# Products of zeros ahead of the first values and in the matrix engine's gaps of the last pair (graph layers, one core)

## The chip, the cores and the metric

The kernel runs on one core of a Trainium2 chip. The metric is the device time of one launch in microseconds (us). The time before is the median of three runs.

## The reference

The input is x, 32 graphs of 256 nodes with 64 features, and an adjacency matrix of zeros and ones for each. Two graph layers follow one another, each with a residual sum and a layer norm. Cut to what matters:

```python
# layer 0 (principal neighbourhood aggregation)
h_mod[n, m] = concat(x[n], x[m]) @ W_pre + b_pre
mean, var   = weighted by adj / deg;  std = sqrt(relu(var) + eps)
mx, mn      = max and min of h_mod over the neighbours m of n
m           = concat(mean, mx, mn, std)
out         = concat(x, m, m * log_deg / AVG, m * AVG / log_deg) @ W_post + b_post
h           = layernorm(x + out)
# layer 1 (gated graph network)
m   = relu(relu(h @ W1 + b1) @ W2 + b2)
msg = relu(adj @ m)
r, z, n = gates of a GRU from (msg @ W_ih.T + b_ih) and (h @ W_hh.T + b_hh)
y   = layernorm(h + (1 - z) * n + z * h)
```

## The kernel before, in words

The 32 graphs are worked through in 16 pairs (`NPAIR`), two graphs b = 0 and 1 at a time. A pair passes through many small stages, and the pairs overlap: tables written by hand (`POOL_STEPS` and its sisters) give each stage a due time, and `due` sorts the stages of all pairs that are under way by due time modulo 40. That gives each engine one fixed order of instructions. The stages of one pair stretch over up to eight rounds of the loop over `PAIRS`. After the last pair has begun its maxima, nothing new comes in, and its last stages stand alone.

The stages on the matrix engine that matter here, in the order of a pair:

- `V` (`values`, L468 and L470): x times the weights. `SQ` (`neighbour_sums`, L448 and L451): sums over the neighbours. `TP` (L478) and `M` (L490): tables of maxima and matches. `SELECT` (`select_tiles`, L499): picks table rows into `main_ps`, which VectorE folds by maximum (L858). The maximum and minimum over neighbours come out of it.
- `U` (`post`, L539 to L541): the product with W_post. ScalarE evicts it (L720), and GpSimd forms y_h (L1051 to L1080), the root of the variance (L1086, L1088) and h (L1098).
- `HT` (`h_transpose`, L548): four transposes of h, evicted by ScalarE to `mh`. `M1` (L554) and `M2` (L561): the two dense products, each with an eviction (L730, L734). GpSimd splits `m2` into three bf16 parts by two subtractions (L1108). `MSG` (`message`, L574): adj times these parts, twelve bf16 products, evicted at L738. `GB` and `GA` (`gates`, L588 and L589): the products of the gates, evicted at L746 and L747. GpSimd, ScalarE and VectorE then form n, the update and the last layer norm.

`V`, `U`, `HT` and so on write to the two banks of `pool_ps` in turn; each waits until the stage two steps before it has been evicted (`emptied`). `main_ps` has six banks, which `SELECT` alone uses in three slots, and the preparation of the weights once (L596 to L608).

At the start VectorE fills constants and counts up `v_pre`; the matrix engine waits for `v_pre` at READY and for the first five loads (`first_in`). ScalarE issues twelve loads of weights by itself (L835 to L841) before it evicts anything.

Of the kernel before, what the change touches and what calls it, by code (L numbers as in the profile page):

```python
# [9 lines left out]
BF16 = mybir.dt.bfloat16  # L10
# [4 lines left out]
P = 128  # L15
# [13 lines left out]
EPS = 1e-5  # L29
AVG = 4.86  # L30
NPAIR = B // 2
TB = 2 * H


# [29 lines left out]
BANK, OTHER_BANKS = 512, 2  # L64
# [45 lines left out]
PE_STEPS = POOL_STEPS | SELECT_STEPS  # L110
PAIRS = range(0, NPAIR + DEPTH)

# [16 lines left out]
def due(place, j):  # L129

    full = sorted(place, key=lambda n: place[n] % SPAN)
    return [(n, Pair(j - int(place[n] // SPAN))) for n in full if 0 <= j - int(place[n] // SPAN) < NPAIR]

# [10 lines left out]
def pool_step(q, name, b=0, t=0):  # L144

    return POOL_STEP.get(((name, b, t), q.j), -1)


def pool_place(q, n):

    k = pool_step(q, *n)
    return k, k % OTHER_BANKS * BANK, k - OTHER_BANKS
# [13 lines left out]
def through(step):  # L166

    return step + 1
# [23 lines left out]
def first(q, b, t):  # L192

    return b == 0 and t == 0 and q.j == 0


def some(n):

    return n > 0


def build(nc, x_tr, adj_tr, w_pre, b_pre, w_post, b_post, w1, b1, w2, b2, w_ih, b_ih, w_hh, b_hh,
          ident_c, match_c, mbias_c, out):
    ctx = ExitStack()
    with ctx:
        def sb(name, shape, dt=F32):
            return ctx.enter_context(nc.sbuf_tensor(name, shape, dt))

        def sem(name):
            return ctx.enter_context(nc.semaphore(name))  # L210


        ident = sb("ident", [P, P])
        match = sb("match", [P, len(BLOCKS), P], BF16)
        mbias = sb("mbias", [P, 1])
        eps_col = sb("eps_col", [P, 1])
# [40 lines left out]
        m_one = sb("m_one", [P, H])  # L257
        m_half = sb("m_half", [P, TB])
        m_ones = sb("m_ones", [P, TB])
        log_c = sb("log_c", [P, TB])  # L260
        rdeg = sb("rdeg", [P, H])
# [9 lines left out]

        u_p = sb("u_p", [P, TB, 3 * D])
        deg_p = sb("deg_p", [P, TB])
        log_deg = sb("log_deg", [P, TB])
        att = sb("att", [P, TB])
# [26 lines left out]
        main_ps = ctx.enter_context(nc.psum_tensor("main_ps", [P, 3 * 2 * BANK], F32))  # L302
# [7 lines left out]
        adj_ld = [sem(f"adj_ld{i}") for i in range(4)]  # L310
        out_st = sem("out_st")
        v_pre = sem("v_pre")
        t_pre = sem("t_pre")
        a_pre = sem("a_pre")
        filled = sem("filled")
# [59 lines left out]
        def _(sp):  # L375
# [39 lines left out]
            def pair(j):  # L415
                for (name, b, _), q in due(SYNC_STEPS, j):
                    if name == "LOAD_X":
                        load_x(q, b)
                    elif name == "LOAD_ADJ":
                        load_adj(q, b)  # L420
                    elif name == "STORE":
                        store(q)
# [5 lines left out]
            for j in PAIRS[1:]:  # L428
                pair(j)
            sp.wait_ge(out_st, 16 * NPAIR)  # L430


        @block.tensor
        def _(pe):
            def empty(past):
                if some(n := through(past)):
                    pe.wait_ge(emptied, n)

            def neighbour_sums(q, b, c, past):

                pe.wait_ge(emptied, through(later(past, pool_step(q, "V", b))))
                pe.wait_ge(of_pair(adj_ld, q, b), q.j // 2 * 16 + 16)
                pe.wait_ge(narrowed, q(2, b + 1))
                adj_fp, adj_b = of_pair(adj_f, q, b), adj_of(q, b)
                for nh in range(H):
                    r = slice(nh * P, (nh + 1) * P)
                    for half in range(H):
                        pe.matmul(pool_ps[:, c + nh * N:c + nh * N + 2 * D], adj_fp[:, half, r],  # L448
                                  c_sq[b][:, half, :], start=(half == 0), stop=(half == H - 1))
                    for half in range(H):  # L450
                        i = pe.matmul(pool_ps[:, c + nh * N + 2 * D:c + nh * N + 2 * D + 1],  # L451
                                      adj_b[:, half, r], ones_col[:], start=(half == 0), stop=(half == H - 1))
                i.then_inc(filled, 1)

            def ms_transpose(q, b, c, past):
                empty(past)
                pe.wait_ge(stat, q(2 * STATS, b * STATS + STATS))
                pe.wait_ge(std_s, q(2, b + 1))
                for nh in range(H):
                    i = pe.transpose(pool_ps[:, c + nh * P:c + (nh + 1) * P], m_s[:, nh, :], ident[:])  # L460
                i.then_inc(filled, 1)
# [32 lines left out]
            def select_tiles(q, d):  # L494


                def one_group(b, i, u, at):
                    rows, t = slice(PAT * u, PAT * (u + 1)), i % 2
                    return pe.matmul(main_ps[:, at:at + N], tab_t[b][rows, i * P:(i + 1) * P],  # L499
                                     onehot[i // 2][rows, t * N:(t + 1) * N], start=True, stop=True)  # L500

                s0 = q(2 * SLOTS, 2 * d)
                slots = [main_slot(s0), main_slot(s0 + 1)]
                if d == 1 and q.j == 0:
                    pe.wait_ge(v_pre, W_ADDED)

                if some(n := folds_before(s0 - 1)):
                    pe.wait_ge(folded, n)
                if some(n := s0 - 1 - folds_before(s0 - 1)):
                    pe.wait_ge(taken, n)  # L510
                pair_of = [divmod(2 * d + n, SLOTS) for n in range(2)]
                for b, i in pair_of:
                    pe.wait_ge(emptied, through(later(pool_step(q, "M", b, i // 2), pool_step(q, "TP", b, i // 4))))
                (b0, i0), (b1, i1) = pair_of
                if b0 == b1:
                    for b, i in pair_of:
                        for u in range(GT):
                            last = one_group(b, i, u, slots[u // 2] + u % 2 * BANK + i % 2 * N)
                else:

                    for u in range(GT):
                        b, i = pair_of[u // 2]
                        one_group(b, i, u, slots[u // 2] + u % 2 * BANK)
                    pe.drain()
                    for u in range(GT):
                        b, i = pair_of[1 - u // 2]
                        last = one_group(b, i, u, slots[1 - u // 2] + u % 2 * BANK + N)
                last.then_inc(selected, 1)
# [75 lines left out]
            def sum_weights():  # L604

                pe.wait_ge(a_pre, 1)
                pe.wait_ge(v_pre, W_SUMMED)
                pe.matmul(main_ps[0:D + 1, 5 * BANK:5 * BANK + 3 * D], wa_t[:], w_sum[:], start=True, stop=True  # L608
                          ).then_inc(t_pre, 1)

            def pair(j):
                for (name, b, t), q in due(PE_STEPS, j):
                    if name == "SELECT":
                        if first(q, b, t):
                            sum_weights()
                        select_tiles(q, t)
                        continue
                    if name == "TP" and first(q, b, t):
                        turn_weights()
                    _, c, past = pool_place(q, (name, b, t))  # L620
                    if name == "M":
                        match_tiles(q, b, t, c, past)
                    elif name == "SQ":
                        neighbour_sums(q, b, c, past)
                    elif name == "MST":
                        ms_transpose(q, b, c, past)
                    elif name == "V":
                        values(q, b, c, past)
                    elif name == "TP":
                        table_transpose(q, b, 4 * t, c, past)  # L630
                    elif name == "U":
                        post(q, b, c, past)
                    elif name == "HT":
                        h_transpose(q, c, past)
                    elif name == "M1":
                        m1_product(q, c, past)
                    elif name == "M2":
                        m2_product(q, c, past)
                    elif name == "MSG":
                        message(q, c, past)  # L640
                    elif name == "GA":
                        gates(q, c, past, 0)
                    elif name == "GB":
                        gates(q, c, past, 2)

            pe.wait_ge(v_pre, READY)
            pe.wait_ge(first_in, FIRST)
            for j in PAIRS:
                pair(j)
# [350 lines left out]
        def _(pool):  # L1000
# [161 lines left out]
            def pair(j):  # L1162
                for (name, b, i), q in due(GPSIMD_STEPS, j):
# [34 lines left out]
                    elif name == "ROOTO":  # L1198
                        second_root(q)

            pool.wait_ge(v_pre, READY)
            for j in PAIRS:
                pair(j)
# [25 lines left out]
```

## Time and profile before

| | |
|---|---|
| median of 3 runs | 712.49 us (712.02 to 712.8) |
| the profiled execution | 707.14 us, its span 705.2 us |
| matrix engine busy | 623.3 us (88%) |
| VectorE busy | 595.4 us (84%) |
| ScalarE busy | 474.8 us (67%) |
| GpSimd busy | 371.8 us (53%) |
| mean granted clock of the matrix engine | 0.978 |

Times in the profile run from the start of the span. PE is the matrix engine, PEld its weight loads, DVE VectorE, ACT ScalarE, POOL GpSimd. The clock is given as a share of full speed, 2.4 GHz; 0.50 is 1.2 GHz. The time of a group of products in the timeline runs from the first one's start to the last one's modelled end.

### The profile page before, as it was taken

The numbers are of one execution on the slowest core, as the hardware profiler recorded it, in microseconds if no ns is written. First come the engines' busy times: TensorE is split into PE (matmuls) and PEld (weight loads), VectorE is DVE, ScalarE is ACT, GpSimd is POOL, SyncE is SP. The second block draws the span as 40 slices with busy tenths as digits, with TensorE's granted clock in tenths as the row PEclk, the third lists the DMA queues.
The fourth block names the chain that finished last, engine by engine and source line by source line (L and its number), as shares of the span: only waits on it lengthen the run. The fifth ranks groups of instructions, "written<-read, shape, count | busy, mean of one in ns | idle before, by whom it ended". The sixth has DMA issues, their size and how long they took to land.

```text
span 705.2 us, 16569 instructions
## 1 busy us (share of the span) xinstructions
PE 623.3 (88%) x5831; PEld 433.9 (62%) x5831; DVE 595.4 (84%) x687; ACT 474.8 (67%) x944; POOL 371.8 (53%) x676
## 2 busy tenths in 40 slices
PE   4888999999999999999999999999999999998841
PEld 3566666667666666766666676666666666665520
DVE  5889899889898998989899898989988898989700
ACT  2664668777776877777676867777686777867411
POOL 3242536465465556645565665546465654645454
PEclk9999999999999999999999999999999999999956
DMA  3100000000100001010100000010010101000001
GB/s 92 39 21 20 17 4 20 20 20 21 27 20 19 9 21 28 20 27 21 27 2 20 27 21 27 20 29 19 1 27 21 27 21 27 1 9 2 8 0 22
DMA packets 22345, 14.61 MB, mean 21 GB/s; under 512 B 11768, under 2 KB 22138, under 8 KB 22266
## 3 DMA queue, kind: packets, MB, share of 16 engines
q1 hardware_dynamic: 20902, 13.26, 7.0%
q8 instruction: 49, 0.80, 0.5%
q10 hardware_dynamic: 1364, 0.30, 0.2%
q14 instruction: 30, 0.25, 0.1%
HBM read 11.46 MB, written 2.10 MB: 19 GB/s over the span
## 4 chain that ended last, share of the span: by engine, by line
PE 66%; DVE 22%; ACT 5%; issue 4%; POOL 2%; ACTq 1%; DVEq 0%; POOLq 0%
PE main_ps L499 25%; DVE ext L858 21%; PE pool_ps L478 6%; PE pool_ps L490 5%; PE pool_ps L588 4%; PE pool_ps L539 4%; PE pool_ps L574 4%; PE pool_ps L448 3%; PE pool_ps L541 3%; PE pool_ps L540 3%; PE pool_ps L554 2%; PE pool_ps L561 2%; PE pool_ps L468 1%; ACT onehot L704 1%; PE pool_ps L548 1%
## 5 line engine op out<-in xcount | busy, mean ns | idle before, releaser
L858 DVE TENSOR_TENSOR ext<-main_ps,ext 128x1024 f32<-128x1024 f32 x384 | 469.9, 1224 | 62.0 <-PE main_ps L499 50.0
L499 PE MATMUL main_ps<-onehot,tab_t 32*128 32x256 f32 x3328 | 243.6, 403 | 15.4 <-DVE ext L858 11.4
L499 PEld LDWEIGHTS main_ps<-onehot,tab_t 32*128 32x128 f32 x3328 | 149.6, 184 | 79.3 <-DVE ext L858 42.4
L704 ACT ACTIVATE onehot<-pool_ps,mbias 128x512 f32<-128x512 f32 (+1 forms) x224 | 143.1, 654 | 37.2 <-PE pool_ps L490 36.9
L478 PE MATMUL pool_ps<-ident,table 128*128 128x128 f32 x416 | 72.7, 288 | 20.8 <-ACT n_parts L747 10.9
L490 PE MATMUL pool_ps<-adjt_all,match 128*128 128x256 bf16 x448 | 83.5, 279 | 8.5 <-ACT onehot L704 3.9
L655 ACT ACTIVATE tab_t<-pool_ps 128x512 f32<-128x512 f32 (+1 forms) x128 | 65.8, 521 | 35.2 <-PE pool_ps L478 35.1
L478 PEld LDWEIGHTS pool_ps<-ident,table 128*128 128x128 f32 x416 | 46.2, 141 | 54.7 <-ACT onehot L704 19.0
L870 DVE TENSOR_TENSOR table<-table,c_val 128x104 f32<-128x104 f32 (+3 forms) x128 | 75.0, 586 | 5.2 <-ACT c_val L655 4.5
L490 PEld LDWEIGHTS pool_ps<-adjt_all,match 128*128 128x128 bf16 x448 | 30.2, 98 | 50.1 <-issue 20.7
L1133 POOL TENSOR_TENSOR r_h<-n_parts,rz 128x256 f32<-128x256 f32 x16 | 11.8, 739 | 83.9 <-ACT n_parts L747 83.9
L720 ACT ACTIVATE u_p<-pool_ps 128x384 f32<-128x384 f32 x32 | 15.7, 492 | 58.8 <-PE pool_ps L541 58.8
L448 PE MATMUL pool_ps<-c_sq,adj_f 128*128 128x128 f32 x256 | 42.0, 302 | 2.9 <-ACT a_tok L655 2.9
L1039 POOL TENSOR_TENSOR adjt_all<-adj_f,zero 128x512 bf16<-128x512 f32 x32 | 34.3, 1070 | 18.3 <-DMA adj_f<-in_adj_tr 18.3
L448 PEld LDWEIGHTS pool_ps<-c_sq,adj_f 128*128 128x128 f32 x256 | 34.2, 194 | 9.3 <-ACT a_tok L655 8.2
L668 ACT ACT_TABLE_LOAD x30 | 38.5, 1283 | 0.5
L588 PE MATMUL pool_ps<-w_gru,mh 128*128 128x256 f32 x128 | 38.0, 393 | 0.7 <-ACT mh L738 0.7
L1108 POOL TENSOR_TENSOR m_r<-m 128x256 f32<-128x256 f32 x16 | 9.8, 614 | 51.4 <-PE pool_ps L490 36.7
L539 PE MATMUL pool_ps<-w_ext,ext_r 128*128 128x192 f32 x128 | 34.7, 352 | 1.7 <-DVE ext_r L884 1.7
L655 ACT ACTIVATE ext<-main_ps 128x1024 f32<-128x1024 f32 x32 | 33.0, 1030 | 2.9 <-PE main_ps L499 2.9
L541 PE MATMUL pool_ps<-w_x,x_t 65*128 65x192 f32 x128 | 31.7, 329 | 0.0
L540 PE MATMUL pool_ps<-w_ms,ms_t 128*128 128x192 f32 x128 | 31.6, 328 | 0.0
(131 smaller groups left out, 995.5 us busy)
## 6 DMA issues: line engine op xcount, KB each, us to landing
adj_f<-in_adj_tr SPq DMA_DIRECT2D x32, 256.0 KB, 3.0
x_t<-in_x_tr SPq DMA_DIRECT2D x32, 64.0 KB, 2.1
out<-y_out SPq DMA_DIRECT2D x16, 128.0 KB, 2.9
match<-in_match SPq DMA_DIRECT2D x1, 448.0 KB, 4.5
w_ext<-in_w_post ACTq DMA_DIRECT2D x2, 48.0 KB
w_ms<-in_w_post ACTq DMA_DIRECT2D x2, 48.0 KB
ident<-in_ident SPq DMA_DIRECT2D x1, 64.0 KB
w_sum<-in_w_post ACTq DMA_DIRECT2D x1, 48.0 KB
```

The costliest lines, as they stand in the source:

```text
L448: pe.matmul(pool_ps[:, c + nh * N:c + nh * N + 2 * D], adj_fp[:, half, r], c_sq[b][:, half, :], start=(half == 0), stop=(half == H - 1))
L478: i = pe.transpose(pool_ps[:, c + (t - t0) * P:c + (t - t0 + 1) * P], table[b][:, GT * t:GT * (t + 1), :].rearrange("p g c -> p (g c)"), i ...
L490: last = pe.matmul(pool_ps[:, c + (t % 2) * N:c + (t % 2 + 1) * N], match[:, i, :], adj_of(q, b)[:, half, :], start=(n == 0), stop=(n == l ...
L499: return pe.matmul(main_ps[:, at:at + N], tab_t[b][rows, i * P:(i + 1) * P], onehot[i // 2][rows, t * N:(t + 1) * N], start=True, stop=True)
L539: pe.matmul(o, ext_r[:, r], w_ext[:], start=True, stop=False)
L540: pe.matmul(o, ms_t[b][:, r], w_ms[:], start=False, stop=False)
L541: i = pe.matmul(o, of_pair(x_t, q, b)[:, r], w_x[:], start=False, stop=True)
L588: pe.matmul(o, mh[:, (t0 + t) * P:(t0 + t + 1) * P], w_gru[:], start=True, stop=False)
L655: return act.activation(o, i, ACT.Copy)
L704: act.activation(onehot[d][:, 0:n], pool_ps[:, c:c + n], ACT.Relu, bias=mbias[:]).then_inc(emptied, 1)
L858: dve.tensor_tensor(ext[b][:], main_ps[:, c:c + 2 * BANK], ext[b][:], ALU.max).then_inc(folded, 1)
L870: dve.tensor_tensor(table[b][:, :, n:2 * n], table[b][:, :, 0:n], v, ALU.max).then_inc(tabled, 1)
```

## The change

A tile `idle` of 128x512 bf16 is set to zero by GpSimd as its first instruction, and a semaphore tells the matrix engine. The matrix engine then multiplies this tile with itself, 512 columns at a time, into the first bank of `main_ps`, which nobody reads before `SELECT` writes it anew: eleven times before its first wait, and in the last pair (q.j = 15) 30 times before `HT`, 2 before `M1`, 2 before `M2`, 7 before `MSG` and 2 before `GB`. These products stand in the engine's order right behind the stage before and ahead of the waits of the stage named.

```diff
+IDLE_AT_FIRST = 11
+IDLE_BEFORE = {'HT': 30, 'M1': 2, 'M2': 2, 'MSG': 7, 'GB': 2}
...
+        idle = sb("idle", [P, BANK], BF16)
...
+        idle_s = sem("idle_s")
...
+            def idle_products(n):
+
+                for _ in range(n):
+                    pe.matmul(main_ps[:, 0:BANK], idle[:, 0:P], idle[:], start=True, stop=True)
+
...
                     _, c, past = pool_place(q, (name, b, t))
+                    if q.j == NPAIR - 1 and name in IDLE_BEFORE:
+                        idle_products(IDLE_BEFORE[name])
                     if name == "M":
...
+            pe.wait_ge(idle_s, 1)
+            idle_products(IDLE_AT_FIRST)
             pe.wait_ge(v_pre, READY)
             pe.wait_ge(first_in, FIRST)
...
+            pool.memset(idle[:], 0.0).then_inc(idle_s, 1)
             pool.wait_ge(v_pre, READY)
```

## Rows read from the trace of the kernel before

**Rows 1.** The page: busy time, share of the span and instructions of each engine.

```profile
PE 623.3 (88%) x5831; PEld 433.9 (62%) x5831; DVE 595.4 (84%) x687; ACT 474.8 (67%) x944; POOL 371.8 (53%) x676
```

**Rows 2.** Chain of waits from 663 us: start us, us, what the end waited for.

```profile
685.17 2.75 PE pool_ps L574 x12
```

**Rows 3.** Timeline, matrix engine, end of the span: start us, us, instructions, idle before and its releaser.

```profile
666.57 0.56 PE L539 MATMUL pool_ps<-w_ext,ext_r 128*128 128x192 f32 x2 [1.72 <-DVE ext_r L884]
...
668.69 0.85 PE L541 MATMUL pool_ps<-w_x,x_t 65*128 65x192 f32 x2
676.74 1.03 PE L548 MATMUL pool_ps<-ident,h 128*64 128x128 f32 x4 [7.20 <-POOL h L1098]
678.45 1.96 PE L554 MATMUL pool_ps<-mh,w_s 64*64 64x512 f32 x2 [0.68 <-ACT mh L655]
681.19 1.97 PE L561 MATMUL pool_ps<-w_s,m_t 65*128 65x64 f32 x8 [0.77 <-ACT m_t L730]
685.17 0.39 PE L574 MATMUL pool_ps<-adjt_all,m 128*64 128x256 bf16 x1 [2.01 <-POOL m_r L1108]
...
688.60 0.70 PE L588 MATMUL pool_ps<-w_gru,mh 128*128 128x256 f32 x2 [0.68 <-ACT mh L738]
...
690.76 0.27 PE L589 MATMUL pool_ps<-b_parts,ones_p 128*128 128x256 bf16 x1
```

**Rows 4.** Slices of 0.25 us; the column before the last two is the granted clock.

```profile
667.75:668.00 0.25, 0.25 (x3) 0.25 (x2) 0.00 (x0) 0.00 (x0) 0.25 (x1) 0.66 0.00 0
...
688.25:688.50 0.25, 0.00 (x0) 0.00 (x0) 0.00 (x0) 0.25 (x1) 0.00 (x0) 0.88 1.11 217
...
695.00:695.25 0.25, 0.00 (x0) 0.00 (x0) 0.00 (x0) 0.00 (x0) 0.25 (x1) 0.78 0.00 0
```

**Rows 5.** The same stages, pair before (timeline), and two chain pieces at 659.93, 663.11.

```profile
652.64 0.60 PE L548 MATMUL pool_ps<-ident,h 128*64 128x128 f32 x4
...
654.25 1.07 PE L554 MATMUL pool_ps<-mh,w_s 64*64 64x512 f32 x2
...
656.81 1.10 PE L561 MATMUL pool_ps<-w_s,m_t 65*128 65x64 f32 x8
...
659.93 1.47 PE pool_ps L574 x12
...
663.11 0.11 PE pool_ps L589
```

**Rows 6.** Timeline of the matrix engine, start, and one window of 5.3 us.

```profile
6.04 1.22 PE L468 MATMUL pool_ps<-x_t,wc_pm 65*128 65x256 f32 x2 [6.04 <-DVE wc_pm L994]
7.05 1.06 PE L470 MATMUL pool_ps<-w_tok,x_t 65*128 65x128 f32 x4
11.00 1.23 PE L448 MATMUL pool_ps<-c_sq,adj_f 128*128 128x128 f32 x4 [2.89 <-ACT a_tok L655]
...
17.04 1.23 PE L490 MATMUL pool_ps<-adjt_all,match 128*128 128x256 bf16 x5 [0.71 <-issue]
...
21.05 1.94 PE L499 MATMUL main_ps<-onehot,tab_t 32*128 32x256 f32 x16
...
31.38 0.71 PE L448 MATMUL pool_ps<-c_sq,adj_f 128*128 128x128 f32 x4
...
11.00:16.30 5.30, 5.27 (x22) 3.98 (x22) 5.07 (x12) 1.43 (x4) 3.44 (x6) 1.00 0.00 0
```

**Rows 7.** Chain of waits at the start.

```profile
8.07 0.50 ACTq L841
...
8.66 1.28 ACT L655
```

**Rows 8.** Timeline of VectorE and GpSimd at the start: a fill and a pass.

```profile
1.69 0.27 DVE L982 MEMSET w_gru<- 128x256 f32 x1
...
8.08 1.04 POOL L1039 TENSOR_TENSOR adjt_all<-adj_f,zero 128x512 bf16<-128x512 f32 x1 [7.66 <-DMA adj_f<-in_adj_tr]
```

## The prediction

> **What bounds the kernel now.** I read the page first: the matrix engine is busy 88% of the span and the vector engine 84% [rows 1]. Both are that full only between the ramps. The change puts work into two places outside the full stretch, so I went to these: the chain of waits at the end and at the start, and beside each the timeline of the matrix engine.
>
> At the end, the last pair has no other pair to hide behind. From 676.74 us on the chain goes strictly from stage to stage: transpose of h, an eviction, the first message product, an eviction, the second, an eviction and two GpSimd subtractions, the neighbour sum, an eviction, the gates: each waits for the one before it [rows 2, 3]. The matrix engine stands 7.20 us before the transpose, waiting for GpSimd's h, and then 0.68, 0.77, 2.01 and 0.68 us before the four stages that follow [rows 3]. Its clock matters here. The granted clock falls from full to 0.50 in the slice 667.75 to 668.00, while the matrix engine is already back at work on the last `U` after an idle 1.72 us, and comes back in the slice 688.25 to 688.50 [rows 4]. So the transpose, both message products and the neighbour sum run at 1.2 GHz; the gates run at 2.4 GHz already. The same stages of the pair before, twenty-odd us earlier, ran at 2.4 GHz: 0.60 us for the transpose against 1.03, 1.07 for the first product against 1.96, 1.10 against 1.97 for the second, and 1.47 against 2.75 on the chain for the neighbour sum [rows 2, 3, 5].
>
> At the start, the column of the clock says 1.00 and the durations say otherwise: four products of `neighbour_sums` took 1.23 us at 11.00 and 0.71 at 31.38 [rows 6]. I go by the durations: the lower level at first, the higher later. But the first values set nothing. They are done at 8.11 us, and the chain until 8.57 is ScalarE issuing its weight DMAs, then a table load of 1.28 us, then the copies; the matrix engine is next needed at 11.00 [rows 6, 7].
>
> **The price of one product of zeros.** It has 512 columns of bf16. One of 256 columns takes 0.11 us of the chain at the higher level [rows 5], so one of 512 takes 0.22. At half the clock that is 0.43; five of 256 columns took 1.23 us at the lower level [rows 6], 0.25 each at most, so 0.49 is the upper bound and I take 0.43. The weights load beside them as they do in those rows. Nothing waits for their result and the bank they write is free: before `HT` the last `U` has waited for all folds.
>
> **The small fillers.** Before M1, M2, MSG and GB stand 2, 2, 7 and 2. At the higher level these are 0.44, 0.44, 1.54 and 0.44 us, within idle times of 0.68, 0.77, 2.01 and 0.68 [rows 3]: the eviction, and before MSG the two subtractions, hide them. Without that cover (lower level) they take 0.86, 0.86, 3.01 and 0.86: late by 0.18, 0.09, 1.00 and 0.18.
>
> **The thirty before HT.** They wait for nothing, so they follow the last `U` at 669.54 and have 7.20 us. All at the higher level: 6.6 us, hidden with 0.6 to spare. All at the lower: 12.9 us, and h is transposed 5.7 us late. If the level is low for c us and then high, the end comes at 6.6 + c/2, so the delay is c/2 - 0.6 where that is positive. What is c? The clock had fallen 1.6 us before 669.54 [rows 3, 4]. The nearest rise is the one at the end: bf16 products begin at 685.17 and the clock is back at about 688.3, 3.1 us later [rows 3, 4]. Bounds: c = 0 (had the clock not fallen in this run at all, which the idle of only 1.72 us leaves possible) and, from the start, where the engine was at work from 17.04 to the end of the first `SELECT` at 22.99, mostly or wholly at the low level [rows 6], about 6. I take c = 3: delay 0.9 us. The ends of the range for this term are 0 and 2.4.
>
> **The gain behind it.** With the clock up when h comes, 1.03 - 0.60 = 0.43, 1.96 - 1.07 = 0.89, 1.97 - 1.10 = 0.87, 2.75 - 1.47 = 1.28: 3.47 us, all on the chain. The gates gain nothing, as they ran at the higher level before. The vector work behind the gates stands on no matrix engine and moves as it is. GpSimd's leftovers of the pair before (z_part, y_o, y_out) begin right behind the second subtraction and end before the gates, so they move too.
>
> The Trainium skill (TensorE: Matmul & The Clock Gate, "Part 4: PE-mode transpose") says that the higher clock does not engage for transposes. By that rule the transpose would give nothing, and the sum would be 0.43 less, 3.04. The rows disagree for this kernel: 0.60 against 1.03 us for the same four [rows 3, 5].
>
> **The start.** GpSimd zeroes the tile first. No row shows this operation; VectorE's fill of 128x256 words took 0.27 us and GpSimd's elementwise pass over 128x512 took 1.04 [rows 8], so between these, say 0.5. The products then run from about 1.3 us (0.9 to 1.9) for 11 x 0.43 = 4.7 us to 6.0, where the values began at 6.04. At worst the values are 0.6 us late against 0.5 of slack before ScalarE is free: cost 0.1 at most. They may raise the clock for the values, which is hidden. Then comes the idle of about 3 us. At the end of the kernel the clock fell 3.0 us after the products stopped (664.85 to 667.9) and 4.0 us after they stopped the second time (691.0 to 695.1) [rows 3, 4]. So here it is low again at 10.2 to 12.2 us, and only what the chain needs after 11.00 can gain: half of 0 to 1.2 us. I take 0.2; bounds +0.1 and -0.6.
>
> **Sum.** -3.47 + 0.9 - 0.2 = -2.8 us against an execution of 707.14 us (span 705.2). The runs shown have a median of 712.49, 5.35 us above it; nothing in the profile tells where these lie, and I take the same difference off: 709.7 us.
>
> **Rivals.**
> - *The clock rises late in the thirty.* It stays low over 4 to 6 us of products. Delay 1.4 to 2.4, so -2.3 to -1.3 with the start's 0.2: 710.7. For it: the start, with its long busy stretch at the low level [rows 6]; against it: the rise 3.1 us after the bf16 products of the neighbour sum. Chance 0.15.
> - *The clock does not hold.* It falls again between the stages, whose gaps are only partly filled, say after the first product. Then M2 and MSG stay slow and their fillers come on top: -0.43 - 0.89 + 0.09 + 1.00 + 0.9 = +0.7 less the start's 0.2, +0.5: 713.0. For it: the fall at 667.9, with the engine at work again for 1.3 us. Against it: the idle left between stages is 0.2 to 0.5 us each. Chance 0.13.
> - *The products of zeros do not raise the clock* (or raise it only at their end), and stand in the queue ahead of h's transpose. +5.7 + 0.18 + 0.09 + 1.00 = +7.0: 719.5. It is slower as soon as c/2 - 0.6 exceeds 3.47, c over 8.1 us, that is 19 of the 30 at the low level. For it: fp32 work filling 11.00 to 16.30 almost wholly left it low [rows 6]. Against it: bf16 products did at 688.3. Chance 0.07.
> - *The start stays high.* The clock, raised by the eleven, survives the idle until 11.00. Products then fill the stretch to the end of the first `SELECT` at 22.99 but for short gaps, as the window shows for 5.27 of 5.30 us [rows 6]. If 7 to 9 us of it set the pace, the ratio of 0.71 to 1.23 gives back 3.0 to 3.8 us: 3 us more gain, 706.7. Against it: both falls came within 4 us of idleness. Chance 0.08.
> - *Nothing to measure*: gain and delay cancel without a single cause. 0.02.
>
> **How the numbers follow.** The forecast has 0.55: its own range is the delay from 0 to 1.5 and the start from +0.1 to -0.6, so 708.4 to 710.6. The range of 8 in 10 adds the late rise, and the part of the case without hold that keeps some of the gain: 708.3 to 711.8. It leaves out the start that stays high and the zeros that do nothing. 0.2% is 1.4 us, about what a measurement of this kernel can tell from no change. Faster: 0.55 + 0.08 + 0.13 of the late rise, 0.76. Slower by over 0.2%: 0.07 and a little of the case without hold, 0.08. The rest, 0.16, is the same.
>
> **What would show it.** In the changed profile the thirty should follow the last `U`, at about 0.43 us first and 0.22 later, and the transpose should start 0 to 2 us after h. The granted clock should be 1.00 from there to the gates. The four stages should take 0.60, 1.07, 1.10 and about 1.47 us, with the evictions between them as before. At the start ScalarE's first table load should still begin at 8.66, and `neighbour_sums` should still take some 1.2 us for four. I am wrong if the clock is low when the transpose starts, if it falls between the stages, or if the products between 11 and 21 us take 0.6 of their old time.

## The result, and the profile after

| | before | after |
|---|---|---|
| median | 708.44 us (13 runs, 706.13 to 712.8) | 704.02 us (13 runs, 702.8 to 711.63) |
| profiled execution | 707.14 us, span 705.2 | 705.08 us, span 703.0 |
| mean granted clock of that execution | 0.978 | 0.981 |

The ratio is 0.9933, with a 95% interval of 0.9909 to 0.9957. So the change saves 0.67%, 4.7 us, and at least 3.0. The forecast was 2.8 us less, 709.7 us, with a range of 708.3 to 711.8. The direction was right and the gain was too small by two fifths. The measured 704.02 lies outside the range.

The end of the changed kernel, timeline of the matrix engine; the columns are those of [rows 3], of which these rows are the counterpart.

```profile
667.88 0.56 PE L549 MATMUL pool_ps<-w_ext,ext_r 128*128 128x192 f32 x2 [1.73 <-DVE ext_r L898]
...
669.77 0.85 PE L551 MATMUL pool_ps<-w_x,x_t 65*128 65x192 f32 x2
670.84 7.39 PE L447 MATMUL main_ps<-idle 128*128 128x512 bf16 x29 [0.22 <-issue]
678.07 0.60 PE L558 MATMUL pool_ps<-ident,h 128*64 128x128 f32 x4
678.50 0.59 PE L447 MATMUL main_ps<-idle 128*128 128x512 bf16 x2
679.35 1.07 PE L564 MATMUL pool_ps<-mh,w_s 64*64 64x512 f32 x2 [0.25 <-ACT mh L669]
...
681.19 1.10 PE L571 MATMUL pool_ps<-w_s,m_t 65*128 65x64 f32 x8 [0.24 <-ACT m_t L744]
682.13 1.68 PE L447 MATMUL main_ps<-idle 128*128 128x512 bf16 x6
684.30 0.27 PE L584 MATMUL pool_ps<-adjt_all,m 128*64 128x256 bf16 x1 [0.50 <-POOL m_r L1122]
...
688.62 0.27 PE L599 MATMUL pool_ps<-b_parts,ones_p 128*128 128x256 bf16 x1
```

(One record of the thirty and one of the seven are missing.) The transpose and the two dense products take exactly the 0.60, 1.07 and 1.10 us of [rows 5]. The fillers fit: 0.25, 0.24 and 0.50 us of idle time remain where [rows 3] had 0.68, 0.77 and 2.01. The clock fell on the way through `U`, as before, and came back between 672.5 and 673, during the thirty. These slices of 0.25 us are laid out as in [rows 4].

```profile
669.25:669.50 0.25, 0.25 (x4) 0.25 (x3) 0.00 (x0) 0.00 (x0) 0.25 (x1) 0.76 0.00 0
672.50:672.75 0.25, 0.25 (x2) 0.15 (x1) 0.00 (x0) 0.00 (x0) 0.25 (x1) 0.50 0.00 0
672.75:673.00 0.25, 0.25 (x3) 0.10 (x1) 0.00 (x0) 0.00 (x0) 0.25 (x1) 0.92 0.00 0
```

The low stretch of the thirty is thus 670.6 to about 672.8, c = 2.2 us. GpSimd's h ended at 677.67. Before, the transpose began 0.15 us after h; here 0.40 after, so it is 0.25 us late.

The start, matrix engine:

```profile
1.30 4.87 PE L447 MATMUL main_ps<-idle 128*128 128x512 bf16 x11 [1.30 <-POOL idle L1215]
6.01 1.22 PE L478 MATMUL pool_ps<-x_t,wc_pm 65*128 65x256 f32 x2
7.03 0.69 PE L480 MATMUL pool_ps<-w_tok,x_t 65*128 65x128 f32 x4
11.02 1.22 PE L458 MATMUL pool_ps<-c_sq,adj_f 128*128 128x128 f32 x4 [3.30 <-ACT a_tok L669]
...
23.32 1.15 PE L509 MATMUL main_ps<-onehot,tab_t 32*128 32x256 f32 x16 [0.60 <-DVE w_x L962]
...
27.65 2.09 PE L509 MATMUL main_ps<-onehot,tab_t 32*128 32x256 f32 x16 [2.49 <-DVE ext L872]
```

Four of the first values' products took 0.69 us where they had taken 1.06 [rows 6]. The clock was low again when `neighbour_sums` began at 11.02: 1.22 against 1.23 before. ScalarE's table load stands at 8.67 against 8.66 [rows 7]. The eleven bought nothing here.

The last of these rows is new. `SELECT` at 27.65 took 2.09 us, after 2.49 of idle. In the profile before, the sixteen products at that place took 1.15 us. The clock had fallen, and it came back at 31 us:

```profile
27.00:27.50 0.50, 0.00 (x0) 0.00 (x0) 0.50 (x1) 0.49 (x2) 0.00 (x0) 1.00 0.00 0
27.50:28.00 0.50, 0.35 (x4) 0.35 (x8) 0.47 (x2) 0.07 (x1) 0.00 (x0) 0.67 0.04 16
...
31.00:31.50 0.50, 0.50 (x5) 0.42 (x3) 0.47 (x2) 0.06 (x1) 0.00 (x0) 0.92 0.00 0
```

After this everything stands 1.3 us later than before (the last `U` at 667.88 against 666.57), and the span is 2.2 us shorter all the same. From that `U` to the end of the gates it is 21.0 us against 24.5. So in the pair of profiles the last pair gained 3.5 us and the start lost 1.3. The question for the runs was what makes the 4.7 us of the measured ratio, and whether the fall at 27 us belongs to the change.

### The profile page after: what moved, and what is told of

Its sections match the earlier page's. It is cut to its first block, busy times and chain, and to the rows that moved or that the text cites. A ratio compares the mean times of both kernels' runs of the same rounds, so it can differ in the third digit from the quotient of the medians.

```text
span 703.0 us, 16676 instructions
## 1 busy us (share of the span) xinstructions
PE 634.8 (90%) x5883; PEld 438.1 (62%) x5885; DVE 594.9 (85%) x687; ACT 474.4 (67%) x944; POOL 371.3 (53%) x677
## 4 chain that ended last, share of the span: by engine, by line
PE 68%; DVE 21%; ACT 5%; issue 4%; ACTq 1%; POOL 1%; DVEq 0%; POOLq 0%
PE main_ps L509 26%; DVE ext L872 20%; PE pool_ps L488 6%; PE pool_ps L500 5%; PE pool_ps L598 4%; PE pool_ps L549 4%; PE pool_ps L584 3%; PE pool_ps L458 3%; PE pool_ps L551 3%; PE pool_ps L550 3%; PE pool_ps L564 2%; PE pool_ps L571 2%; PE pool_ps L478 1%; ACT onehot L718 1%; ACT u_p L734 1%
## 5 line engine op out<-in xcount | busy, mean ns | idle before, releaser
L488 PE MATMUL pool_ps<-ident,table 128*128 128x128 f32 x416 | 72.7, 288 | 20.8 <-ACT n_parts L761 10.9
L500 PEld LDWEIGHTS pool_ps<-adjt_all,match 128*128 128x128 bf16 x448 | 30.2, 98 | 50.5 <-issue 21.1
```

What stands on the lines that cost most here:

```text
L488: i = pe.transpose(pool_ps[:, c + (t - t0) * P:c + (t - t0 + 1) * P], table[b][:, GT * t:GT * (t + 1), :].rearrange("p g c -> p (g c)"), i ...
L500: last = pe.matmul(pool_ps[:, c + (t % 2) * N:c + (t % 2 + 1) * N], match[:, i, :], adj_of(q, b)[:, half, :], start=(n == 0), stop=(n == l ...
```

## The experiments

Times are medians; each ratio is to the kernel before, run on the same chip in the same rounds. The three groups ran on three chips, so across groups only the ratios compare. "Last pair" is the stretch from the first product of the last `U` to the end of the last of the gates in the one profiled execution; before_again, the kernel before profiled once more, has 26.0.

| kernel | median us (runs) | ratio, 95% interval | last pair us |
|---|---|---|---|
| the kernel before, with the next four | 711.97 (35) | | 24.5 in the first profile |
| first_only | 711.91 (12) | 1.0002, 0.9972 to 1.0031 | 23.7 |
| last_only | 705.15 (12) | 0.9922, 0.9889 to 0.9955 | 20.2 |
| ht_only | 709.38 (12) | 0.9973, 0.9945 to 1.0002 | 23.7 |
| fillers_only | 710.42 (12) | 0.9993, 0.9965 to 1.002 | 23.4 |
| the kernel before, with the next three | 709.68 (17) | | |
| u_guard | 704.17 (12) | 0.9937, 0.9906 to 0.9968 | 20.2 |
| start_held | 701.08 (6) | 0.9866, 0.9828 to 0.9903 | 21.1 |
| held | 700.35 (6) | 0.9861, 0.9823 to 0.9898 | 20.2 |
| the kernel before, with the next three | 711.65 (22) | | |
| thirteen | 703.33 (9) | 0.9900, 0.9865 to 0.9934 | 21.0 |
| five | 703.75 (10) | 0.9909, 0.9876 to 0.9941 | 20.2 |
| held_late | 701.84 (8) | 0.9891, 0.9858 to 0.9924 | 20.2 |

The last column holds the answer for the last pair. The three traces with none of its products have 24.5, 26.0 (before_again) and 23.7 us, 24.7 on average. The five traces with all of its products as in the change, and nothing more in the last pair (the changed kernel, last_only, start_held, thirteen, five), have 21.0, 20.2, 21.1, 21.0 and 20.2, 20.7 on average. The difference is 4.0 us, with no overlap between the two groups.

### Which part of the change gains

**first_only**

```diff
-IDLE_BEFORE = {'HT': 30, 'M1': 2, 'M2': 2, 'MSG': 7, 'GB': 2}
+IDLE_BEFORE = {}
```

> Only the eleven products ahead of the first values; none in the last pair. Theory (the gain is the last pair's alone): the clock rises during the first values and is low again before 11 us, the chain up to 20 us is unchanged, ratio 0.999 to 1.001. Rival (the start carries part of the gain, the 1 to 2 us by which the measured -4.7 us exceeds the 3.5 us that the last pair's stages gave in the profile): 0.997 to 0.9985 and products between 11 and 21 us shorter in some executions.

**last_only**

```diff
-IDLE_AT_FIRST = 11
+IDLE_AT_FIRST = 0
```

> The products of the last pair as in the change, none at the start (the tile is zeroed all the same). Theory: the whole gain of the change, -3.5 us and the ratio about 0.995; transpose, two dense products and neighbour sum at 0.60, 1.07, 1.10 and 1.47 us. Rival (the start gives part): 0.9965 or nearer to one.

The eleven at the start are worth nothing by themselves: 1.0002, though 0.3% either way is not excluded. The last pair's products are worth 0.9922, 5.6 us by the median and 3.2 to 7.9 by the interval: the whole change, and more than the 3.5 us that the theory named. That the gain is the last pair's alone held.

**ht_only**

```diff
-IDLE_AT_FIRST = 11
-IDLE_BEFORE = {'HT': 30, 'M1': 2, 'M2': 2, 'MSG': 7, 'GB': 2}
+IDLE_AT_FIRST = 0
+IDLE_BEFORE = {'HT': 30}
```

> Only the thirty products before the transpose of h, no fillers behind. Theory (fillers are needed to hold the clock through the idle of 0.7, 0.8 and 2.0 us): transpose and first product at the high level, a fall before or in the neighbour sum, so between -1.3 and -2.2 us, ratio 0.997 to 0.998. Rival (once up, it holds over such short idle times): all four stages at the high level, -3.5 us, the same as with the fillers.

The chain of waits of this kernel, as in [rows 2], shows where it goes:

```profile
676.11 0.61 PE pool_ps L558 x4
...
677.38 1.08 PE pool_ps L564 x2
...
679.23 1.12 PE pool_ps L571 x8
...
682.34 2.75 PE pool_ps L584 x12
...
685.76 1.22 PE pool_ps L598 x2
```

Three stages at the high level. Then the clock falls at 680.7 in the idle before the neighbour sum, which takes its old 2.75 us. The gates, which had been fast before, now take 1.22 us for the first two products where they took 0.70. In this execution the gates give back all that the three stages had gained: 14.3 us from the transpose to the end of the gates, as before. In this trace it is the missing fillers that let the gain go. The median, 0.9973, is in line with the theory's range, but its interval touches 1, and it also just overlaps that of last_only.

**fillers_only**

```diff
-IDLE_AT_FIRST = 11
-IDLE_BEFORE = {'HT': 30, 'M1': 2, 'M2': 2, 'MSG': 7, 'GB': 2}
+IDLE_AT_FIRST = 0
+IDLE_BEFORE = {'M1': 2, 'M2': 2, 'MSG': 7, 'GB': 2}
```

> Only the 2, 2, 7 and 2 products behind the transpose, none before it. Theory: the transpose and the first product stay at the low level (1.03 and 1.96 us), the fillers there are late by 0.18 and 0.09 us, the clock rises about 3 us after the transpose begins, then the second product and the neighbour sum gain 0.87 and 1.28: -1.9 us, ratio 0.9973. Rival (without the thirty the clock is still low at the neighbour sum): its seven fillers are 1.0 us late, +1.3 us, ratio 1.002.

Both were off. The chain:

```profile
676.04 1.03 PE pool_ps L558 x4
677.08 0.85 PE main_ps L447 x2
677.93 1.89 PE pool_ps L564 x2
679.82 0.97 PE main_ps L447 x2
680.79 1.77 PE pool_ps L571 x8
682.57 2.98 PE main_ps L447 x7
685.54 1.44 PE pool_ps L584 x12
```

The clock did not rise 3 us after the transpose began, but at 685.4, 9 us after. All three stages ahead of it stayed slow, and the fillers were on the chain themselves. Only the neighbour sum gained. Against the 14.3 us before, the stretch from the transpose to the end of the gates took 14.1. The clock stayed low through fp32 products with two fillers at a time in between, and came back at the end of the seven in a row.

**sixty**

```diff
-IDLE_BEFORE = {'HT': 30, 'M1': 2, 'M2': 2, 'MSG': 7, 'GB': 2}
+IDLE_BEFORE = {'HT': 60, 'M1': 2, 'M2': 2, 'MSG': 7, 'GB': 2}
```

> The change with 60 products ahead of the transpose of h where it has 30. Theory (they stand in the queue ahead of the transpose, 0.22 us each at the high level): the last product ends about 13.1 us after U at the high level and up to 14.5 with a low stretch, so the transpose begins 5.5 to 7 us after h, 5.5 to 7 us more than the change. Rival (the engine takes the transpose ahead of products that wait for nothing): no later than in the change.

```profile
669.51 13.11 PE L447 MATMUL main_ps<-idle 128*128 128x512 bf16 x60
682.46 0.60 PE L558 MATMUL pool_ps<-ident,h 128*64 128x128 f32 x4
```

h was ready at 676.72, the transpose began at 682.46: 5.6 us late by the usual 0.15. One execution, a span of 707.4 us. Products in the queue are not overtaken. Sixty took 13.1 us wholly at the high level, 0.22 each.

### Why the median moved more than the last pair's stages

**before_again**: the kernel before, unchanged, profiled once more.

> The kernel before, one more execution with a profile. Theory (the profiled execution was a lucky one: its gates ran at 2.4 GHz, and in others they run at 1.2 GHz, or the clock falls about 28 us): a span of 707 to 711 us, with the gates taking 4.7 us on the chain and not 2.5, or products at 28 to 38 us at the low level. Rival (the executions differ outside the matrix engine): a longer span with the same low stretches as in the first profile.

Its span is 708.0 us, 2.8 longer than in the first profile. Two places of the timeline make it up:

```profile
27.69 2.09 PE L499 MATMUL main_ps<-onehot,tab_t 32*128 32x256 f32 x16 [2.49 <-DVE ext L858]
...
689.68 1.22 PE L588 MATMUL pool_ps<-w_gru,mh 128*128 128x256 f32 x2 [0.68 <-ACT mh L738]
```

The clock fell at 27 us here too, so that fall is not made by the change alone. It stands in three of the four traces that have the eleven and neither the thirteen nor the five, and at 27 or 29 us in two of the five without the eleven: too few to say whether the eleven make it more frequent. It costs 1.3 us (the last `U` at 667.92 against 666.57; the first `U` after 80 us at 84.42 against 83.09). In the last pair the clock came back only at 693.3, so three quarters of the gates ran at the low level: 26.0 us from the last `U` to their end against 24.5. The first profile had shown the kernel before in a favourable execution.

The gates are the smaller part of how executions differ. Up to the last pair, last_only is the kernel before but for the fill of the tile, yet its last `U` began 8.0 us later than in the first profile. The clock had been low from 29 to 39 us and from 60 to 70 us, and everything was 8.0 us late by the `U` at 91 us, which the first profile has at 83.09:

```profile
91.06 0.59 PE L549 MATMUL pool_ps<-w_ext,ext_r 128*128 128x192 f32 x2
...
674.56 0.56 PE L549 MATMUL pool_ps<-w_ext,ext_r 128*128 128x192 f32 x2 [1.73 <-DVE ext_r L898]
```

In before_again that `U` was 1.3 us late, at 84.42, and the last `U` 1.3 us late too. So what sets these executions apart ahead of the last pair arises in the first 90 us, by the clock.

The executions with no profile point the same way. From each one's span and mean granted clock, the time that the record has at the low level is about 2 x (1 - clock) x span; the low stretch at the start, where the column says 1.00, is not in it. Of the kernel before, the shortest (704.4 us) had 27 us of it, the middle ones (709 to 710) 37 to 44, and one of 714.5 had 54. In the rounds of the result, the shortest of the changed kernel is 3.3 us below the shortest before (702.8 against 706.13), about the last pair's gain in the first two profiles. In which place each of these executions was slow is not shown.

### Can the start be had as well

**u_guard**

```diff
+                    if q.j == NPAIR - 1 and (name, b) == ("U", 1):
+                        s = stream(q, 1, SLOTS - 3)
+                        pe.wait_ge(folded, folds_before(s + 1))
+                        idle_products(7, main_slot(s))
```

(`idle_products` takes the column and the tensor to write to from here on.)

> The change, and seven more products of zeros in the idle 1.72 us before the last U, so that the clock does not fall there. Theory (the fall at 669.5 in the changed profile came of that idle time): the granted clock stays 1.00 from there to the gates, U takes 2.3 us and not 2.8, the thirty end before h: about 0.5 us less than the change, ratio to the kernel before 0.992. Rival (it falls anyway, and nothing moves): the ratio of the change, 0.9933.

In the trace the clock stays at 1.00 from before `U` to after the gates, and the last pair takes 20.2 us against 21.0 in the change. The median, 704.17, does not show it: 0.9937 and 0.9933 are the same. last_only reached 20.2 us without the guard, since the clock did not fall at `U` in that execution. What the guard prevents does not happen every time, and half a microsecond is less than these rounds can tell.

**start_held**

```diff
+                        if q.j == 0 and t == 2:
+                            k, c, past = pool_place(q, ("M", 1, 0))
...
+                            empty(past)
+                            idle_products(5, c, pool_ps)
...
+                    if name == "SQ" and first(q, b, 0):
+                        idle_products(13)
```

The thirteen fill the idle before the first neighbour sums, the five that before the third `SELECT`; the five go to the bank of `pool_ps` that `M` takes next, once it is empty.

> The change, with thirteen products of zeros ahead of the first neighbour sums (the idle from 7.7 to 11.0 us) and five ahead of the third SELECT of the first pair (the idle from 25.2 to 27.7). Theory (the eleven alone give nothing since the clock falls in the idle after the first values; held, the start gains): products from 11 to 21 us in 0.6 of their time, 3 us less than the change, and no fall at 27.5, another 1.3: ratio 0.988 to 0.990. Rival (the start up to 21 us is set by ScalarE, VectorE and GpSimd once the products are short): under 1 us less, 0.992.

```profile
7.01 2.97 PE L447 MATMUL main_ps<-idle 128*128 128x512 bf16 x13
11.04 0.71 PE L458 MATMUL pool_ps<-c_sq,adj_f 128*128 128x128 f32 x4 [1.06 <-ACT a_tok L676]
...
20.76 1.15 PE L509 MATMUL main_ps<-onehot,tab_t 32*128 32x256 f32 x16 [0.59 <-DVE w_mean L964]
...
23.18 1.25 PE L447 MATMUL pool_ps<-idle 128*128 128x512 bf16 x5 [0.58 <-ACT tab_t L676]
24.93 1.15 PE L509 MATMUL main_ps<-onehot,tab_t 32*128 32x256 f32 x16 [0.50 <-DVE ext L879]
```

The first `neighbour_sums` begins at the same time and takes 0.71 us, not 1.22. The second `SELECT` begins at 20.76, not 23.32, and the third at 24.93 at the high level. The median is 701.08 us, ratio 0.9866, and the six executions lie between 700.2 and 701.41, where u_guard's, in the same rounds, lay between 702.92 and 710.01. Theory held, with a little more gain than its range. The chain between 10 and 23 us is now mostly VectorE's tables and weight sums, not products. The rival was wrong on the size of the gain, but names what bounds the start next.

**thirteen** and **five** are start_held without the one or the other; the edits are shown against start_held:

```diff
-                            idle_products(5, c, pool_ps)
+                            idle_products(0, c, pool_ps)
```

> The change with the thirteen ahead of the first neighbour sums, but without the five ahead of the third SELECT. Theory (two separate gains: the products from 11 to 21 us at the high level, 2.6 us, and no fall about 27 us): the start is as short as with both, up to 21 us, but in some executions the clock falls about 27 us, so a spread of several us and a median 1 to 3 us above the one with both, ratio 0.988 to 0.991. Rival (a clock held from the start doesn't fall at 27 us either): the time with both, 0.987.

```diff
-                        idle_products(13)
+                        idle_products(0)
```

> The change with the five ahead of the third SELECT, but without the thirteen. Theory: products from 11 to 21 us at the low level as in the change, and no fall about 27 us, so 1 to 3 us less than the change with a small spread between executions, ratio 0.989 to 0.991. Rival (five products are too few in an idle of 2.5 us, or the clock is still low then): the change's ratio 0.9933 and its spread.

Both keep a spread: spans of 698.5 to 704.3 us with thirteen alone, 700.3 to 705.2 with five alone, against 698.3 to 699.3 with both. For five the theory had a small spread, and that missed. The ratios of both lie in the ranges of their theories, but both intervals still reach 0.9933, so that each alone gains over the change rests on the traces. In thirteen, the first `neighbour_sums` took 0.71 us and the second `SELECT` began at 20.76, as in start_held. In five, `neighbour_sums` took 1.23 us again and the clock came back only at 24.6, before the five; the third `SELECT` took 1.15. The shortest execution of five is 1.8 us longer than that of thirteen (700.3 against 698.5), somewhat less than the 2.6 us forecast for the thirteen. In thirteen's trace the clock did not fall in the idle before the third `SELECT`, which began at 25.07 after 2.47 us without a product and took 1.15. So a fall there in its longer executions, as the theory has it, is not shown.

**held_late**: held without the eleven.

```diff
-IDLE_AT_FIRST = 11
+IDLE_AT_FIRST = 0
```

> All the products added, but not the eleven at the start. Theory (the level must be raised before the idle after the first values; the thirteen start low at 8.1 us and take 5.6 us where 2.9 are free): the first neighbour sums begin about 2 us late, the clock rises about then, and of the 2.6 us little is left: 1.5 to 2.5 us slower than with the eleven. Rival (the thirteen raise it by themselves in time): within 0.5 us of it.

```profile
7.92 5.30 PE L447 MATMUL main_ps<-idle 128*128 128x512 bf16 x13
13.05 0.61 PE L458 MATMUL pool_ps<-c_sq,adj_f 128*128 128x128 f32 x4
```

The thirteen run at the low level, `neighbour_sums` starts 2.0 us late and then fast. Its third `SELECT` begins at 26.41, against 24.96 in held, and its last `U` at 665.21 against 663.89: 1.3 to 1.5 us in the traces, at or just below the near end of the theory's range. The ratios, 0.9891 and 0.9861, have overlapping intervals. So in the traces the eleven are worth something once their effect is held.

**held** has the guard and start_held's products together.

> Both of the former together, the best version in sight. Theory: 3.5 to 5 us less than the change, ratio 0.986 to 0.989, and a smaller spread between executions than the 9 us of the change, since the falls that came in some executions only are filled. Rival: the spread stays as it is, since the falls come in other places, and the ratio is 0.99 or more.

700.35 us, ratio 0.9861, six executions between 700.14 and 701.74. It has the lowest ratio of all, within noise of start_held, and the spread is small, as its theory said. Its mean granted clock is 0.993: the record has it low only after the gates, where no product follows. The eleven at the start still take 0.43 us each, as in the changed kernel.

## Why the prediction was wrong, step by step

- **The price of a product of zeros**: right, 0.43 us low (eleven in 4.7, tail apart) and 0.22 high (sixty in 13.1).
- **Fillers hidden**: right to 0.1 us.
- **The delay of the transpose, "I take c = 3: delay 0.9 us"**: c was 2.2 in the trace, the formula gives 0.5, measured 0.25. In last_only and five the clock had not fallen at `U` and c was 0: the last of the thirty ended 0.7 us before the transpose began, which was not late. The term was too large by 0.6 us in the one and 0.9 in the others.
- **The gain of the four stages, 3.47 us**: right where it speaks. 1.03 to 0.60, 1.96 to 1.07, 1.97 to 1.10 and 2.75 to 1.48 on the chain.
- **"The gates gain nothing, as they ran at the higher level before"**: this is the step that failed. It took one execution for the kernel. In before_again three quarters of the gates ran low, worth 1.5 us more. In first_only, which has none of the last pair's products either, they ran high, but `U` ran high as well, which it had not in the first profile. So the term was 0 to 1.5 us, not 0. By the averages of the traces the last pair gained 4.0 us (24.7 against 20.7) where the sum had 2.6 (3.47 less 0.9). The remaining 0.7 us to the measured 4.7 lies inside its interval, which begins at 3.0.
- **"nothing in the profile tells where these lie, and I take the same difference off"**: this failed too, and it put the time outside the range. The 5.35 us between the profiled execution and the median was a sign that executions differ, and what differs is the clock, most of all in the first 90 us: in last_only that alone put 8.0 us between two executions. The three runs shown had a median of 712.49; the thirteen had 708.44. With the measured ratio alone the three would have given 707.7, still 0.6 below the range, so the size of the gain counts as well.
- **The start, 0.2 us**: the mechanism was as said. It rose at about 7.1 us, fell at 10.6, and `neighbour_sums` still took 1.22 us. The gain was 0 in the trace, and first_only's ratio is 1.0002.
- **The rival "the start stays high"** did not happen in the change. start_held made it happen. By the second `SELECT` it was worth 2.6 us, less than the rival's 3.0 to 3.8. With the fall at 27 us filled as well, which the prediction did not see since the first profile had none, the last `U` began 4.1 us earlier (663.83 against 667.88).
- **The rival "the clock does not hold"** is what ht_only shows, at the neighbour sum, once the fillers are gone.

The transposes run at the higher level in every trace where the clock was up, 0.60 us against 1.03. So the rule of the Trainium skill that was weighed (TensorE: Matmul & The Clock Gate, "Part 4: PE-mode transpose"), by which the higher clock does not engage for transposes, does not hold here. Another of its passages does: the same page, in "Part 1: The HAM clock gate", warns not to trust the recorded clock events without a cross-check. The changed kernel's column says 1.00 for 1 to 6 us while each product of 512 columns took 0.43, twice its price at the high level.

## What to carry to other kernels

Where one stage waits for the next and the matrix engine idles between, look at its clock before anything else, by the durations of the same products elsewhere in the trace. Products of zeros can raise the clock ahead of a chain and hold it through the idle, if there are no more of them than the idle has room for, and every idle on the way is filled: raising it without holding it gained nothing at the start (1.0002) and little at the end (0.9973, with an interval that touches 1). When the runs shown lie well above the profiled execution, take another profile or widen the range before building a sum on the first.

## What the runs showed of the hardware that was not expected

- The granted clock came back after very different stretches of work. It stayed low from 676 to 685.4 us in fillers_only, through fp32 products with pairs of fillers in between, and from 10.6 to 20.8 in the changed kernel, through mostly fp32 products. But in that same kernel it came back at 31 us, 3.4 us after a stretch of nearly all fp32 products began at 27.65. It came back 2.2 us after the thirty of the changed kernel began, and about 5 us after the thirteen of held_late began (5.30 us for thirteen, where 2.97 is their time at the high level in held). What decides the delay is not shown; the prediction's c = 3 lies within this scatter.
- Products of zeros raised the level and held it: in held the products run at the high level from the first values on, and the record has no low slice up to the end of the gates.
- The clock fell in some executions at about 27 or 29 us and in others not at all. It was low for 4 us in before_again and the changed kernel, and for 10 us in first_only, u_guard and last_only. An unchanged kernel's spans reach from 704 to over 714 us; its two traces and last_only's start tie 1.3 to 8.0 us of this to the clock.
